# A second graph-attention layer whose masks are made whole instead of from packed signs

**Trace summary.** One profiled execution on the slowest core, in us unless ns is written; L12 is line 12 of the kernel. 1 busy time (PEld: TensorE's weight loads), 2 busy tenths in 40 slices (PEclk: granted clock), 3 DMA queues, 4 the chain that ended last, 5 costly groups with the idle time before them and its releaser, 6 DMA issues.

```text
span 1416.4 us, 78047 instructions
## 1 busy us (share of the span) xinstructions
PE 1356.6 (96%) x29282; PEld 1345.5 (95%) x29282; DVE 1150.7 (81%) x4217; ACT 1194.8 (84%) x1244; POOL 518.8 (37%) x1031
## 2 busy tenths in 40 slices
PE   8599999999999999999997779999999999999998
PEld 7499999999999999999997679999999999999998
DVE  2988888888998888888887787777777777777776
ACT  3687888888888888888883499999999999999994
POOL 2145655655565565556552001111111111111112
PEclk8799999999999999999998779999999999999999
DMA  8679999999999999999993210000000000000000
GB/s 184 177 128 189 199 194 205 207 200 197 198 203 197 205 200 202 202 200 201 200 190 87 83 44 8 6 7 7 7 7 7 7 7 7 7 6 6 7 7 11
DMA packets 116719, 156.21 MB, mean 110 GB/s; under 512 B 47744, under 2 KB 48128, under 8 KB 116672
## 3 DMA queue, kind: packets, MB, share of 16 engines
q0 software_dynamic: 74224, 136.09, 53.1%
q1 hardware_dynamic: 41872, 17.39, 5.0%
q10 hardware_dynamic: 576, 2.10, 0.4%
HBM read 285.48 MB, written 4.26 MB: 205 GB/s over the span
## 4 chain that ended last, share of the span: by engine, by line
PE 92%; DVE 5%; issue 2%; ACT 0%; DMA 0%; SPq 0%; POOL 0%; DVEq 0%; POOLq 0%; ACTq 0%
PE acc_steep L644 35%; PE acc_shallow L644 34%; PE pack L629 20%; PE feat L589 1%; PE turn L563 1%; PE feat L592 1%; DVE work L957 0%; DVE steep_values L867 0%; DMA a_cols<-in_L_gnn_a 0%; DVE packed_adj L860 0%; DVE adj_in L860 0%; DVE adj_in L854 0%; DVE packed_adj L854 0%; DVE late L710 0%; DVE adj_in L756 0%
## 5 line engine op out<-in xcount | busy, mean ns | idle before, releaser
L401 ACT ACTIVATE sign<-thresholds,s_row 128x2048 bf16<-128x2048 f32 x512 | 1017.2, 2000 | 68.7 <-PE pack L629 59.7
L644 PE MATMUL acc_steep<-steep_values,work 128*128 128x130 f16 x8192 | 565.6, 221 | 10.0 <-DVE work L957 8.5
L644 PE MATMUL acc_shallow<-shallow_values,work 128*128 128x130 f16 x8192 | 560.2, 220 | 3.4 <-issue 3.4
L644 PEld LDWEIGHTS acc_steep<-steep_values,work 128*128 128x128 fp8e4 x8192 | 484.7, 98 | 12.3 <-issue 9.2
L644 PEld LDWEIGHTS acc_shallow<-shallow_values,work 128*128 128x128 fp8e4 x8192 | 481.6, 97 | 3.7 <-issue 3.7
L629 PE MATMUL pack<-powers,sign 128*128 128x8 bf16 x8192 | 439.7, 166 | 9.4 <-issue 6.9
L629 PEld LDWEIGHTS pack<-powers,sign 128*128 128x128 bf16 x8192 | 386.3, 96 | 11.2 <-issue 11.1
L296 POOL DMA_DIRECT2D adj_in<-in_adj x512 | 290.2, 570 | 158.3 <-PE pack L629 95.5
L311 POOL TENSOR_SCALAR e_mid<-e_mid 128x64 f32<-128x64 f32 x128 | 76.2, 596 | 654.8 <-DVE e_mid L997 654.7
L629 PE MATMUL pack<-powers,adj_in 128*128 128x8 bf16 x4096 | 265.3, 166 | 11.1 <-DVE adj_in L756 6.3
L629 PEld LDWEIGHTS pack<-powers,adj_in 128*128 128x128 bf16 x4096 | 246.7, 96 | 10.7 <-issue 10.6
(11 more groups left out here) (173 smaller groups left out, 712.0 us busy)
## 6 DMA issues: line engine op xcount, KB each, us to landing
adj_in<-in_adj POOLq DMA_DIRECT2D x512, 256.0 KB, 7.3
thresholds<-threshold SPq DMA_DIRECT2D x16, 512.0 KB, 8.2
packed_adj<-in_x_turned ACTq DMA_DIRECT2D x4, 512.0 KB, 6.4
x_in<-in_x SPq DMA_DIRECT2D x64, 32.0 KB, 5.1
x_after_layer<-x_out SPq DMA_DIRECT2D x64, 32.0 KB, 3.9
x_in<-x_after_layer SPq DMA_DIRECT2D x64, 32.0 KB, 1.8
out_x<-x_out SPq DMA_DIRECT2D x64, 32.0 KB, 1.5
adj_in<-x_after_layer POOLq DMA_DIRECT2D x2, 512.0 KB, 8.6
```

The source lines that it names most:

```text
L401: nc.scalar.activation(sign[:, slot:slot + 2, :].rearrange("p a b -> p (a b)"), thresholds[:, c * CHUNK:(c + 2) * CHUNK], ACT.Sign, bias=s ...
L644: mm = pe.matmul(acc[w][:, 0:values.shape[2] * C1], work[:, w, b, :], values[:, b, :, :].rearrange("p t c -> p (t c)"), start=(b == 0), st ...
```

**Timings so far.**

| | before |
|---|---|
| median of three runs | 1413.44 us (1408.23 to 1415.92) |
| the profiled execution's own time / its span | 1418.09 us / 1416.4 us |
| busy: PE, ACT, DVE, POOL | 1356.6, 1194.8, 1150.7, 518.8 us |
| busy in 900 to 1100 us: PE, ACT, DVE, POOL | 200.00, 185.97, 153.57, 36.78 us |
| granted clock in 900 to 1100 us; mean of the span | 1.00; 0.971 |
| product matmuls (L644) | 16384 in all |
| packing matmuls (L629) of signs; of the adjacency | 8192; 4096 |

**Computes.**

```
h  = x @ W;  f1 = h @ a1;  f2 = h @ a2          # h is max(layernorm(x), 0) @ W
e  = leaky_relu(f1[:, None] + f2[None, :], slope)
attention = softmax(where(adj > 0, e, very_negative), axis=1)
x  = x + elu(attention @ h)                     # slope 0.2 in layer 0, 0.01 in layer 1
```

**Modification.** Layer 0 stays. Layer 1 goes by super rows of eight row tiles and groups of eight blocks (64 groups in all), with all eight PSUM banks as accumulators, one per row tile. ScalarE writes the sign as int8 for one block by 1024 rows (seven blocks of eight from the second super row on; the eighth is a GpSimd comparison; in the first super row all eight are ScalarE's). VectorE unpacks the adjacency of a group, ANDs it with the signs to the shallow mask and XORs the two to the steep mask. Epilogues, loads and stores are for eight row tiles at once. The pieces for layer 1 (of the narrow branch), from the diff:

```diff
+        steep_slabs = [slabs[0][:, n] for n in range(2)]
+        shallow_slabs = [slabs[0][:, 2], slabs[0][:, 3], slabs[2][:, 0], slabs[2][:, 1]]
...
+            for S in range(1, SUPERS):
+                for g in range(SWEEP):
+                    pool.wait_ge(group_used, SWEEP * S + g - 3)
                     pool.nop(nofuse=True)
...
+                    nc.gpsimd.tensor_scalar(shallow_slabs[g % 4].bitcast(U8)[:, GB - 1, :],
+                                                thresholds[:, S * ROWS * P:(S + 1) * ROWS * P],
+                                                minus_d[:, (g + 1) * GB - 1:(g + 1) * GB], 64.0,
+                                                ALU.is_lt, ALU.mult).then_inc(block_compared, 1)
...
+                        for b in range(by_scalar(S)):
+                            nc.scalar.activation(slab[:, b, :], thresholds[:, bass.ds(S * ROWS * P, ROWS * P)],
+                                                 ACT.Sign, bias=s_row[:, g * GB + b:g * GB + b + 1]
+                                                 ).then_inc(block_signed, 1)
...
+                        for b0, b1 in spans:
+                            for r in range(ROWS):
+                                if first and b0 == 0:
+                                    if not isinstance(S, int):
+                                        pe.wait_ge(bank_read, ROWS * S + (r + 1 - ROWS))
...
+                                part(r, 1, b0, b1)
+                                mm = part(r, 0, b0, b1)
...
-                            if kind == 0 and l == 1:
-                                continue
...
+                    def unpack_group(S, g):
+                        if not (isinstance(S, int) and g < 2):
+                            dve.wait_ge(group_used, SWEEP * S + g - 1)
+                        dve.nop(nofuse=True)
+                        words = packed_super[:, bass.ds(S * ROWS, ROWS), g * GB:(g + 1) * GB, :]
+                        to = steep_slabs[g % 2].bitcast(U16).rearrange("p b (t w) -> p t b w", t=ROWS)
+                        for b in range(BITS // 2):
+                            shift, op = (6 - b, ALU.logical_shift_left) if b <= 6 else (1, ALU.logical_shift_right)
+                            ins = nc.vector.tensor_scalar(to[:, :, :, b * WORDS:(b + 1) * WORDS], words, shift,
+                                                          TWO_TWICE, op, ALU.bitwise_and)
+                        ins.then_inc(unpacked, 1)
...
+                        if p == pieces_of(S, g) - 1 and not isinstance(S, int):
+                            dve.wait_ge(block_compared, compared_count(S, g))
...
+                        dve.wait_ge(block_signed, signed_count(S, g, (p + 1) * size))
+                        dve.nop(nofuse=True)
+                        nc.vector.tensor_tensor(shallow, shallow, steep, ALU.bitwise_and).then_inc(shallow_made, 1)
+                        dve.wait_ge(shallow_made, piece_count(S, g, p))
+                        dve.nop(nofuse=True)
+                        nc.vector.tensor_tensor(steep, steep, shallow, ALU.bitwise_xor).then_inc(steep_made, 1)
...
+                        with dve.Fori(1, SUPERS) as S:
+                            prepare(S, 0)
+                            read_banks(S - 1, narrow)
+                            prepare(S, 1)
+                            finish_rows(S - 1, 0)
...
+                            prepare(S, 6)
+                            prepare(S, 7)
+                        read_banks(SUPERS - 1, narrow)
+                        for stage in range(5):
+                            finish_rows(SUPERS - 1, stage)
```

More of the change, by code:

```diff
@@ L51 @@
 I32 = mybir.dt.int32
+I8 = mybir.dt.int8
 U16 = mybir.dt.uint16
+U8 = mybir.dt.uint8
 U32 = mybir.dt.uint32
@@ L73, in two_layer_graph_attention @@
     VB = BLOCKS // VALUE_PARTS
+    ROWS = 8
+    SUPERS = TILES // ROWS
+    GB = 8
+    SWEEP = BLOCKS // GB
+    FINE = 2
     GROUPS = BLOCKS // GROUP
@@ L158, in two_layer_graph_attention @@
         feat = [ps(f"feat{h}", [P, 512]) for h in range(2)]
+        banks = [acc[0][:, 0:512], acc[1][:, 0:512], pack[0][:].rearrange("p a b -> p (a b)"),
+                 pack[1][:].rearrange("p a b -> p (a b)"), feat[0][:, 0:512], feat[1][:, 0:512],
+                 turn[0][:, 0:512], turn[1][:, 0:512]]
         consts_in = sem("consts_in")
@@ L219, in two_layer_graph_attention, with pieces_of, piece_count, by_scalar @@
         out_stored = sem("out_stored")
+        part_scaled = sem("part_scaled")
+        part_cut = sem("part_cut")
+        block_signed = sem("block_signed")
+        block_compared = sem("block_compared")
+        minus_d_ready = sem("minus_d_ready")
+        unpacked = sem("unpacked")
+        shallow_made = sem("shallow_made")
+        steep_made = sem("steep_made")
+        group_used = sem("group_used")
+        row_done = sem("row_done")
+        low_read = sem("low_read")
+        opening_ready = sem("opening_ready")
+        bank_read = sem("bank_read")
+        mean_read = sem("mean_read")
+        ends_step = sem("ends_step")
+        ends_neg = sem("ends_neg")
+        ends_exp = sem("ends_exp")
+        ends_ready = sem("ends_ready")
+        rows_loaded = sem("rows_loaded")
+        def pieces_of(S, g):
+            return 4 if isinstance(S, int) and S * SWEEP + g < FINE else 2
+        def piece_count(S, g, p):
+            if isinstance(S, int) and S * SWEEP + g < FINE:
+                return 4 * (S * SWEEP + g) + p + 1
+            return 2 * SWEEP * S + 2 * g + 2 * FINE + p + 1
+        def by_scalar(S):
+            return GB if isinstance(S, int) else GB - 1
+        def signed_count(S, g, blocks):
+            if isinstance(S, int):
+                return GB * (SWEEP * S + g) + blocks
+            return (GB - 1) * SWEEP * S + SWEEP + (GB - 1) * g + min(blocks, GB - 1)
+        def compared_count(S, g):
+            return SWEEP * S + (g + 1 - SWEEP)
+        def shallow_slab(S, g):
+            if isinstance(S, int) and S * SWEEP + g < 6:
+                return first_shallow_slabs[g % 2]
+            return shallow_slabs[g % 4]
         EPI_STEPS = 5
+        ENDS_STEPS = 11
         block = ctx.enter_context(nc.Block())
@@ L269, in _, with super_rows @@
                 if l == 1:
-                    with sp.Fori(0, TILES) as k:
-                        rows(k)
+                    def super_rows(S):
+                        if isinstance(S, int):
+                            sp.wait_ge(group_used, 6)
+                        else:
+                            sp.wait_ge(out_stored, 16 * (TILES + S))
+                        sp.nop(nofuse=True)
+                        there = bass.ds(S * ROWS * P, ROWS * P)
+                        sp.dma_start(rows_io, x1[there, :].rearrange("(t p) f -> p t f", p=P)
+                                     ).then_inc(rows_loaded, 16)
+                        sp.wait_ge(ends_ready, S + 1)
+                        sp.nop(nofuse=True)
+                        sp.dma_start(out[there, :].rearrange("(t p) f -> p t f", p=P), rows_io
+                                     ).then_inc(out_stored, 16)
+                    super_rows(0)
+                    with sp.Fori(1, SUPERS) as S:
+                        super_rows(S)
                     continue
@@ L302, in _ @@
             load_adj(1, 1)
[L303 to L309, removed]
-                    pool.nop(nofuse=True)
[L311 to L328, removed]
-                    continue
[L330 to L344, removed]
@@ new lines, in _, with rows @@
+            load_adj(2, 0)
+            def rows(k):
+                pool.wait_ge(epi, EPI_STEPS * (k + 1))
+                pool.nop(nofuse=True)
+                nc.gpsimd.tensor_scalar(e_mid[:, 1, :], e_mid[:, 0, :], 0.0, None, ALU.min).then_inc(neg_ready, 1)
+                nc.gpsimd.tensor_scalar(e_mid[:, 3, :], e_mid[:, 0, :], 0.0, -1.0, ALU.max, ALU.add
+                                        ).then_inc(elu_step, 1)
+                pool.wait_ge(elu_step, 2 * k + 1)
+                pool.wait_ge(x_in_loaded, 16 * (k + 1))
+                pool.nop(nofuse=True)
+                nc.gpsimd.tensor_tensor(e_mid[:, 3, :], e_mid[:, 3, :], x_in[:], ALU.add).then_inc(elu_step, 1)
+                pool.wait_ge(elu_step, 2 * k + 2)
+                pool.wait_ge(exp_ready, k + 1)
+                if not (isinstance(k, int) and k == 0):
+                    pool.wait_ge(out_stored, 16 * k)
+                pool.nop(nofuse=True)
+                nc.gpsimd.tensor_tensor(x_out[:], e_mid[:, 3, :], e_mid[:, 2, :], ALU.add).then_inc(out_ready, 1)
@@ new lines, in _ @@
+            load_adj(3, 1)
+            rows(0)
+            with pool.Fori(0, (TILES - 4) // 2) as j:
+                load_adj(2 * j + 4, 0)
+                rows(2 * j + 1)
+                load_adj(2 * j + 5, 1)
+                rows(2 * j + 2)
+            pool.wait_ge(chunk_packed, CHUNKS * (TILES - 1))
+            x1_blocks = x1.rearrange("(b p) f -> p b f", p=P)
```

(147 more changed lines are left out.)

411 lines of the change are left out of this document (301 added, 110 removed).

**Predicted.** VectorE was taken to bound the second layer: start at 807 us, first eight groups to 884, 56 groups at 8.0 us to 1332, tail 20 to 1352, comparison 17, given as 1368 us; range 1335 to 1412.

**Effect.** Change in run time: +2.4%.

The kernel after takes 1448.11 us (median of four runs, 1439.0 to 1449.4) against 1412.27 us before; the ratio is 1.0235, 95% interval 1.0209 to 1.0261. It is slower, where 1368 us was forecast. The profiled execution has a span of 1447.7 us, 31.3 us more than before.

A forecast was written before the change was run, and what follows sets the result against it.

The forecast's parts named there:

- TensorE stops being the limit, VectorE becomes it, ScalarE and GpSimd stay below it: Second layer, per group: TensorE 7.6 us, VectorE 7.7, near 8.0 with waits, ScalarE 7.0 to 7.7, GpSimd under 6.9.
- VectorE's own work is 8.0 us a group: Second layer: unpacking 1.75 us, four and/xor passes 4.6, bank reads and float passes 1.35; 7.7, with waits near 8.0.
- A comparison beside VectorE costs 0.3 us a group, 17 us in all: Second layer: a longer GpSimd comparison in each group may cost 0.3 us, 17 us over the layer.
- the strong form of this: Comparison holds VectorE up for most of its length, 1.5 us a group more; with longer and/xor passes 9.6, 1440 us.
- 56 groups follow each other at VectorE's rate: Second layer after the first eight groups: 56 groups at 8.0 us are 448 us, from 884 to 1332 us.
- The first eight groups are done at 884 us: Second layer's start: values begin at 807 us; eight groups with the splitting of values take 77 us of VectorE.
- The tail is 20 us: End of the second layer: the last group, its banks, rows and store add 20 us, from 1332 to 1352 us.
- 1352 and 17 us: Whole kernel: 1352 us summed through the tail, plus 17 us for the comparison beside VectorE; given as 1368 us.

**Why the prediction was wrong.**

The main cause of the measured outcome: in its new form the second layer is limited by VectorE, and two things lengthen VectorE's time there. (It goes by super rows of eight row tiles, each of eight groups; for a group VectorE unpacks the adjacency and makes four passes, two AND and two XOR.) GpSimd's comparisons, one a group for every eighth mask, run beside VectorE and cost 43.8 us over the seven later super rows; without them the kernel took 1397.3 us. The turn of VectorE's own loop over super rows costs 26 to 32 us; with the loop written out the kernel took 1411.1 us. With neither it took 1371.8 us, faster than before by 3.0%. With the comparisons alone gone the new form is faster than before by 1.0%, with the loop alone written out it is level; with both there it is slower, 1448.1 us against 1412.3.

Step by step:

- *TensorE stops being the limit, VectorE becomes it, ScalarE and GpSimd stay below it.* Right. From 900 to 1400 us VectorE waited for TensorE 0.6 us. With all eight masks of a group given to ScalarE the kernel took 1398.0 us, as without the eighth mask.
- *VectorE's own work is 8.0 us a group.* Nearly. Free of both costs the later super rows took 458.0 us, 8.2 us for each of 56 groups with 7.3 us of waits for TensorE among them; the unpack took 1.7 us, a pass 1.22 us at a spacing of 1.14 to 1.33, bank reads 3.3 us a super row.
- *A comparison beside VectorE costs 0.3 us a group, 17 us in all.* This step failed in size. It was taken from one pair of unpacks, 1.82 against 1.70 us beside a 64-column addition, and only a little was added for a 1024-column comparison. The runs show 38.0 to 43.8 us, 0.7 to 0.8 us a group. Single VectorE instructions were held, by 0.6 to 0.85 us in most cases, one beside most comparisons and two beside some: an unpack of 2.54 in place of 1.71 us, an XOR of 2.00 in place of 1.23. From 900 to 1400 us the unpack lost 20.8 us so (416 instructions, 336 ns on average in place of 286) and the XOR 14.3 (103, 1381 or 1347 ns in place of 1225). The forecast named the strong form of this as its way to the slower side (1.5 us a group, 1440 us). The measured cost is half of that. That its 9.6 us a group lies near the measured 9.5 is chance: the other half came from the next step.
- *56 groups follow each other at VectorE's rate.* This step failed too: it left out the loop, a term put at nothing. The loop's body is eight groups, eight bank reads and the finish of eight row tiles, and at each of six turns VectorE stood still for 4.0 to 4.2 us with nothing to wait for. Of the 26.0 to 31.8 us, the six pauses are 24.5 us. Most of the rest is shorter waits: from 900 to 1340 us VectorE stood idle ahead of unpacks (the pauses left out) and of ANDs for 8.4 and 8.7 us with the loop, and for 5.1 and 6.4 with it written out.
- *The first eight groups are done at 884 us.* Ten late: VectorE came to the second super row at 894. Only VectorE's work had been added up, but ScalarE makes all eight masks there, and with the first cuts of values it was busy from 808 to 890 us but for two pauses of 3.3 and 3.9 us; VectorE waited 5.8 us for its masks and 1.6 us for TensorE, and the first two comparisons lengthened an unpack and an XOR by some 1.6 us together. No run tried this stretch by itself. This is the timeline of ScalarE in the kernel after:

```profile
start us, us, engine line op out<-in xcount [idle before <-releaser]
...
810.08 8.41 ACT L513 ACTIVATE adj_in<-thresholds,s_row 128x1024 int8<-128x1024 f32 x8
...
850.53 8.43 ACT L513 ACTIVATE adj_in<-thresholds,s_row 128x1024 int8<-128x1024 f32 x8 [3.29 <-PE turn L790]
...
873.10 16.74 ACT L513 ACTIVATE work<-thresholds,s_row 128x1024 int8<-128x1024 f32 x16 [3.92 <-issue]
889.75 14.65 ACT L513 ACTIVATE adj_in<-thresholds,s_row 128x1024 int8 x14
...
```

- *The tail is 20 us.* Right: VectorE's last mask was ready at 1428.0, the end came at 1447.7.

The account closes: values from 806.7, 87.4 us to the second super row, 533.9 us for 56 groups (9.5 each, forecast 8.3), 19.7 us of tail, 1447.7 us together. (The forecast's terms, 1352 and 17 us, add up to 1369, not 1368.) Of the 80 us of the miss the first eight groups have 10 and the 56 later ones 69: some 21 to 27 from the comparison beyond its 17, 26 to 32 from the loop, 53 for both. The rest, some 16 us, is what VectorE still needed above 8.0 us a group with both gone: 7.3 us of it were waits for TensorE, the remainder is 0.15 us a group.

**What to carry to other kernels.**

Work given to an idle GpSimd is not free when VectorE is the limit: price it by what it takes from VectorE, not by GpSimd's busy time, and compare it with the engine that has room, here ScalarE at no cost. When the limiting engine runs in a loop with a long body, look for a pause at each turn, as idle time with the releaser "issue", and put it into the sum. (VectorE also ran in a loop before, two row tiles a turn, and none of its waits from 860 to 1400 us has this releaser; whether the length of the body makes the difference was not tried.) Equal shapes with unequal means in the groups by line, and a maximum far from the median by source line, were the sign here that another engine held the instruction.

**What the runs showed of the hardware.**

- GpSimd's comparison of 1024 floats, two operations and a result of one byte, took 3.98 us at 1120.80 us while VectorE ran next to nothing, and 4.3 to 4.5 us on average from 900 to 1400 us (spans on GpSimd are rough in the profile). So most of its length is GpSimd's own. Next to it, some VectorE instructions with SBUF inputs were held, while the bank reads, which take an input from PSUM, kept their 0.28 to 0.29 us (those that began from 901.56 to 904.16 us ran inside one comparison). The Trainium skill says in "GPSIMD Engine Reference", section 8, that GpSimd shares its SBUF interfaces with VectorE and that contention arises with VectorE instructions in a two-port mode or with two SBUF inputs. The trace agrees in part: the unpack (up to 1135 ns from 286) and two-input instructions such as the XOR (up to 2082 ns from 1225) were held, but the AND, with two SBUF inputs as well, was not (1222 ns on average). Which mode an instruction ran in, no run shows.
- The hold was not spread over the comparison's length: ANDs that began inside a comparison, as at 1130.58 us, kept their 1.21 to 1.24 us. Why the hold comes in single pieces of 0.6 to 0.85 us, and which instruction it meets, was not tried.
- VectorE's pause of 4.0 to 4.2 us at the turn of its loop went away in straight code, and 22 packets on a queue named for instructions with it. The Trainium skill says in "Runtime: NRT & Kernel Launch", section "Instruction fetch mechanics", that a taken branch whose target is outside what the engine holds forces a fetch before execution can go on. The trace agrees: the six turns cost 24.5 us of idle VectorE, and two or three packets of that queue fall into the 6 us around each.
